# Layer 0's gate and up products as three float32r products of split weights and inputs, with the ternary pieces spread three per tile over four tiles

## The edit

Weights and inputs of layer 0's gate and up are each kept as a float32r high part and a float32r rest, and each block is summed from three products (high by high, high by rest, rest by high). ScalarE makes an input's high part and VectorE its rest, for each tile; VectorE makes both parts of the weights. The next input is turned behind block 1 instead of block 0. The ternary pieces stand three per tile in all four tiles, behind blocks 2, 4, 5 in tile 0 and 0, 2, 4 in the others. Their scratch moves from `vall_a` to `attn_a`, and some statistics and the second down weights move to later blocks.

```diff
-TERN_BY_TILE = TERN // (NTILE - 1)
-TURN_IN_AT = 0
+TERN_BY_TILE = TERN // NTILE
+TURN_IN_AT = [1, 0]
+PIECES = [[2, 4, 5]] + [[0, 2, 4]] * (NTILE - 1)
...
-            def group_sums(i):
+            def group_sums(i, turned):
                 pe.wait_ge(t_abs, i + 1)
-                pe.wait_ge(S[0]["f_hT"], CH * (i // TERN_BY_TILE + 2))
+                pe.wait_ge(S[0]["f_hT"], CH * turned)
...
-                    if L == 0:
-                        pe.wait_ge(s["f_hT"], CH * (n + 1))
-                    else:
-                        pe.wait_ge(s["hp_ready"], n + 1)
+                    pe.wait_ge(s["hp_ready"], n + 1)
                 for m in range(2):
                     for k in range(CH):
                         if L == 0:
-                            mm = pe.matmul(ps[:, bank + m, :], gu0[k][:, m, P * c:P * (c + 1)], hT[:, n % 2, k, :],
-                                           start=(k == 0), stop=(k == CH - 1))
+                            for i, (w, h) in enumerate(((gu_high, h_high), (gu_high, h_low), (gu_low, h_high))):
+                                mm = pe.matmul(ps[:, bank + m, :], w[k][:, m, P * c:P * (c + 1)], h[:, n % 2, k, :],
+                                               start=(k == 0 and i == 0), stop=(k == CH - 1 and i == 2))
...
-                        if c == TURN_IN_AT and n + 1 < NTILE:
+                        if c == TURN_IN_AT[L] and n + 1 < NTILE:
                             turn(s, "f", n + 1, lambda n, k: xn[:, n % 2, k, :])
                         if L == 0 and piece_at(n, c) is not None:
-                            group_sums(piece_at(n, c))
+                            group_sums(piece_at(n, c), min(n + 1 + (c >= TURN_IN_AT[0]), NTILE))
...
-                        if c == TURN_IN_AT + 1 and n + 1 < NTILE:
+                        if piece_at(n, c + 1) is not None:
+                            ternary_input(piece_at(n, c + 1))
+                        if c == TURN_IN_AT[L] + 1 and n + 1 < NTILE:
                             features(L, "f", n + 1, 2)
-                        if n == 0 and c in (TURN_IN_AT + 1, TURN_IN_AT + 2):
-                            ternary_input(c - TURN_IN_AT - 1)
-                        if piece_at(n, c) is not None and piece_at(n, c) + 2 < TERN:
-                            ternary_input(piece_at(n, c) + 2)
+                            hidden_high(L, n + 1)
...
                         for k_ in range(CH):
-                            ins = dve.tensor_scalar(gu0[k_].rearrange("p m n -> p (m n)"), graw[k_].rearrange("p m n -> p (m n)"),
-                                                    -128.0, None, ALU.add)
+                            if k_ == 0:
+                                dve.wait_ge(S[0]["vb"], 2 * UNITS)
+                            own.step(dve.tensor_scalar(gu_high[k_][:, :, :].rearrange("p m n -> p (m n)"),
+                                                       graw[k_].rearrange("p m n -> p (m n)"), -128.0, None, ALU.add))
+                        for k_ in range(CH):
+                            ins = dve.scalar_tensor_tensor(out=gu_low[k_][:, :, :].rearrange("p m n -> p (m n)"),
+                                                           in0=graw[k_].rearrange("p m n -> p (m n)"), scalar=-128.0,
+                                                           in1=gu_high[k_][:, :, :].rearrange("p m n -> p (m n)").bitcast(F32),
+                                                           op0=ALU.add, op1=ALU.subtract)
                         ins.then_inc(w_conv, 1)
...
                 statistics(EARLY)
+                if L == 0:
+                    hidden_low(0)
                 add_attention(s, OWN_UNIT)
...
+                            if c == DOWN_AT + 1 and n + 1 < NTILE:
+                                hidden_low(n + 1)
...
-                            if n == NTILE - 1 and c == DOWN_AT + 2:
+                            if n == NTILE - 1 and c == C0 - 1:
                                 next_statistics(n - 1)
```

More of the change, by code:

```diff
@@ L182 @@
 TERN = 12
-TERN_BY_TILE = TERN // (NTILE - 1)
-TURN_IN_AT = 0
+TERN_BY_TILE = TERN // NTILE
+TURN_IN_AT = [1, 0]
+PIECES = [[2, 4, 5]] + [[0, 2, 4]] * (NTILE - 1)
+assert all(len(p) == TERN_BY_TILE for p in PIECES)
 def piece_at(n, c):
-    first = C0 - TERN_BY_TILE
-    return TERN_BY_TILE * n + c - first if c >= first and n < NTILE - 1 else None
+    n, c = n + c // C0, c % C0
+    return TERN_BY_TILE * n + PIECES[n].index(c) if n < NTILE and c in PIECES[n] else None
 DOWN_AT = 2
@@ L253, in adaln_two_layers @@
         xres = sb("xres", [P, NT, D])
-        hT = sb("hT", [P, 2, CH, TILE])
+        hT_at, hT_a = arena("hT", 2 * CH * TILE)
+        hT = carve(hT_a, 0, [2, CH, TILE], F32)
         xn = sb("xn", [P, 2, KT, D])
@@ L267, in adaln_two_layers @@
         sgu = sb("sgu", [P, 2, C0])
-        w0 = sb("w0", [P, CH, 3 * D])
+        w0_at, w0_a = arena("w0", CH * 3 * D)
+        w0 = carve(w0_a, 0, [CH, 3 * D], F32)
         w1 = sb("w1", [P, CH, D + 2 * KV_HEADS * DK])
@@ L304, in adaln_two_layers @@
         raw1 = carve(ks_a, 0, [12, TILE], F32)
-        tsc = carve(vall_a, 0, [12, TILE], BF16)
+        tsc = carve(attn_a, 0, [12, TILE], BF16)
         tabs = carve(shared, 28672, [2, TILE], BF16)
-        above = carve(vall_a, 12288, [2, 2, TILE], BF16)
+        above = carve(attn_a, 12288, [2, 2, TILE], BF16)
         graw = [carve(qs_a, 24576 * k, [2, HP0], I32) for k in range(CH)]
         draw = carve(ks_a, 24576, [C0, D], I32)
-        gu0 = [carve(qs_a, 24576 * k, [2, HP0], F32) for k in range(CH)]
+        gu_high = [over(f"gu_high{k}", at, [2, HP0]) for k, at in enumerate((w0_at, vall_at))]
+        gu_low = [over(f"gu_low{k}", qs_at + 24576 * k, [2, HP0]) for k in range(CH)]
+        h_high = over("h_high", vall_at + 8 * HP0, [2, CH, TILE])
+        h_low = over("h_low", hT_at, [2, CH, TILE])
         wd0 = [carve(qs_a, 8 * HP0 + 10240 * b, [C0, D], F32) for b in range(B)]
@@ L599, in turn_ready @@
                 if ph == "f" and n >= 2 and s is S[0]:
-                    pe.wait_ge(t_scale, TERN_BY_TILE * (n - 1))
+                    pe.wait_ge(t_scale, TERN_BY_TILE * (n - 1) + 1)
             def project(L, n):
@@ L1001, in copy_out, with hidden_high @@
                 act.activation(accs[:, half, :], ps[:, 0, :], ACT.Copy).then_inc(s["ac"], 1)
-            def hidden_high(n):
-                s = S[1]
+            def hidden_high(L, n):
+                s = S[L]
                 act.wait_ge(s["f_hT"], CH * (n + 1))
                 if n >= 2:
-                    act.wait_ge(s["gu_mm"], gate_use(1, n - 2, C1 - 1) + 1)
-                act.activation(hp[:, 0, n % 2], hT[:, n % 2], ACT.Copy).then_inc(s["hp_hi"], 1)
+                    act.wait_ge(s["gu_mm"], gate_use(L, n - 2, [C0, C1][L] - 1) + 1)
+                act.activation(hp[:, 0, n % 2] if L else h_high[:, n % 2], hT[:, n % 2], ACT.Copy).then_inc(s["hp_hi"], 1)
             def gated_high(m):
@@ L1041, in silus @@
                             square(m - 1)
-                        if c == TURN_IN_AT + 1 and n + 1 < NTILE:
+                        if c == TURN_IN_AT[L] + 1 and n + 1 < NTILE:
                             features(L, "f", n + 1, 2)
-                            hidden_high(n + 1)
+                            hidden_high(L, n + 1)
                 if L and n == NTILE - 1:
@@ L1076, in _ @@
                 features(L, "f", 0, 2)
-                if L:
-                    hidden_high(0)
+                hidden_high(L, 0)
                 if L == 0:
@@ L1336, in hidden_low @@
                 def hidden_low(n):
+                    high, low = (hp[:, 0, n % 2], hp[:, 1, n % 2]) if L else (h_high[:, n % 2], h_low[:, n % 2])
                     dve.wait_ge(s["hp_hi"], n + 1)
-                    dve.tensor_tensor(hp[:, 1, n % 2], hT[:, n % 2], hp[:, 0, n % 2].bitcast(F32),
-                                      ALU.subtract).then_inc(s["hp_ready"], 1)
+                    dve.tensor_tensor(low, hT[:, n % 2], high.bitcast(F32), ALU.subtract).then_inc(s["hp_ready"], 1)
                 add_attention(s, EARLY)
@@ L1405, in _ @@
                                 normalise(s, "f", EARLY)
-                            if n == 1 and c == 0:
+                            if n == 1 and c == DOWN_AT:
                                 statistics(OWN_UNIT)
-                            if n == 1 and c == DOWN_AT:
                                 normalise(s, "f", OWN_UNIT)
+                            if n == 2 and c == DOWN_AT:
                                 down_weights(1)
```

## The computation

```python
def _qlinear(x, wq, scale):
    W = (wq.astype(jnp.float32) - ZERO_POINT) * scale[:, None]   # wq: 704 x 256, integers 0 to 31; ZERO_POINT 128
    return jnp.einsum('bsd,hd->bsh', x, W)
gate = jax.nn.silu(_qlinear(x, wq_gate, s_gate))
up = _qlinear(x, wq_up, s_up)
return _qlinear(gate * up, wq_down, s_down)
...
h = _layernorm(x, axis=-1) * (1 + cb) + sb
x = x + gb * _L0_ffn_ref(h, ...)
```

```python
scale = jnp.clip(jnp.mean(jnp.abs(w_g), axis=-1, keepdims=True), 1e-08, None)
q = jnp.clip(jnp.round(w_g / scale), -1, 1)
w_hat = (q * scale).reshape(w.shape)
return w + jax.lax.stop_gradient(w_hat - w)
```

## The kernel as it stood

| what | value |
|---|---|
| median of 3 runs | 963.13 us (961.71 to 964.68) |
| the profiled execution, its time and its span | 963.3 us, 961.6 us |
| TensorE busy over the span | 883.2 us (92%) |
| VectorE, ScalarE, GpSimd busy | 747.5, 479.4, 300.9 us |
| layer 0's gate and up on TensorE (L782), first and last start | 362.7 to 481.2 us |
| layer 0's gate and up, start to start of its weight loads | 0.43 us |
| granted TensorE clock from 440 to 520 us, and from 540 to 560 us | 1.00 and 0.50 |
| conversion of the gate and up weights on VectorE (L1294) | 352.25 to 354.27 us; the next division starts at 356.22 us |
| one ternary piece: VectorE (L1359, L1370, L1372); GpSimd (L1505 to L1508) | about 2.9 us; about 5.1 us |
| two gate weight products on GpSimd (L1498) | 2.5 us |

### Profiler output for the unedited kernel

How to read it: one execution, slowest core, us unless ns; L and a number is a source line. 1 busy time by engine, 2 the same in 40 slices (tenths; PEclk the granted TensorE clock), 3 DMA queues, 4 the chain that set the end, 5 groups by cost and what they waited for, 6 DMA issues and landing times. The chain is left out here.

```text
span 961.6 us, 17815 instructions
## 1 busy us (share of the span) xinstructions
PE 883.2 (92%) x5086; PEld 459.9 (48%) x5086; DVE 747.5 (78%) x1820; ACT 479.4 (50%) x702; POOL 300.9 (31%) x456
## 2 busy tenths in 40 slices
PE   5998999999999999999999489999999999878995
PEld 3662433333433655655664223443344334656775
DVE  6749898998898266977778799889889874677664
ACT  2540766666666454231144306666666666465542
POOL 1340132112221112765535501222112223144355
PEclk9985999999999799999998659999999999999998
DMA  8397542355310303010012512110111000000001
GB/s 311 90 202 127 67 62 36 40 67 66 49 18 1 105 32 122 1 44 1 0 42 64 113 29 43 44 36 15 37 42 42 1 2 1 1 0 19 5 22 44
DMA packets 44665, 49.12 MB, mean 51 GB/s; under 512 B 8242, under 2 KB 38082, under 8 KB 44354
## 3 DMA queue, kind: packets, MB, share of 16 engines
q1 hardware_dynamic: 44608, 48.41, 23.8%
HBM read 35.66 MB, written 12.33 MB: 50 GB/s over the span
## 5 line engine op out<-in xcount | busy, mean ns | idle before, releaser
L991 ACT ACTIVATE shared<-ps 128x1024 f32<-128x1024 f32 (+3 forms) x384 | 297.6, 811 | 178.7 <-PE ps L683 176.6
L667 PE MATMUL ps<-ks_a,qs_a 96*128 96x512 bf16 (+3 forms) x768 | 234.4, 356 | 22.9 <-ACT vall_a L977 9.8
L1536 POOL TENSOR_SCALAR_AFFINE_SELECT shared<-shared 128x256 f32<-128x256 f32 x256 | 102.7, 408 | 436.0 <-ACT shared L991 432.7
L1206 DVE TENSOR_REDUCE mraw<-ps 128x1 f32<-128x512 f32 (+2 forms) x352 | 227.7, 681 | 14.5 <-PE ps L667 6.4
L683 PE MATMUL ps<-qs_a,ks_a 99*128 99x512 bf16 (+3 forms) x768 | 182.3, 331 | 0.7 <-ACT shared L991 0.4
L667 PEld LDWEIGHTS ps<-ks_a,qs_a 96*128 96x128 bf16 x768 | 69.2, 100 | 200.7 <-DVE mraw L1206 95.4
L701 PE MATMUL ps<-shared,vbuf 128*32 128x512 f32 (+3 forms) x1536 | 164.3, 501 | 0.7
L1203 DVE CUSTOM_DVE_ANT_0 ps<-ps,causal 128x384 f32<-128x384 f32 (+1 forms) x256 | 152.5, 652 | 7.2 <-PE ps L667 5.1
L683 PEld LDWEIGHTS ps<-qs_a,ks_a 99*128 99x128 bf16 x768 | 65.7, 99 | 65.1 <-ACT shared L991 36.5
L782 PE MATMUL ps<-hT,qs_a 128*128 128x512 f32 x192 | 85.2, 592 | 0.0
L786 PE MATMUL ps<-hp,gu1r 128*128 128x512 f32 x256 | 64.2, 404 | 12.4 <-DVE qs_a L1456 12.2
(11 more groups left out here) (166 smaller groups left out, 1095.3 us busy)
## 6 DMA issues: line engine op xcount, KB each, us to landing
qs_a<-q_parts SPq DMA_DIRECT2D x96, 128.0 KB, 3.8
ks_a<-k_parts SPq DMA_DIRECT2D x48, 128.0 KB, 5.6
q_parts<-shared SPq DMA_DIRECT2D x16, 192.0 KB, 2.8
q_parts<-attn_a SPq DMA_DIRECT2D x16, 192.0 KB, 2.8
xres<-in_x SPq DMA_DIRECT2D x4, 512.0 KB, 8.3
ks_a<-in_guT SPq DMA_DIRECT2D x1, 2048.0 KB, 7.4
out<-xres SPq DMA_DIRECT2D x4, 512.0 KB, 3.0
k_parts<-shared SPq DMA_DIRECT2D x4, 384.0 KB, 7.0
```

The source lines that it names most:

```text
L667: mm = pe.matmul(ps[:, bank, n * j:n * (j + 1)], qs[0:M_ROW, slot, half, h, P * q:P * (q + 1)], ks[0:M_ROW, slot, 0 if L else h, at:at + n ...
L991: act.activation(prob[:, k % RING, 2 * pair:2 * pair + 2, 0:TILE - off], ps[:, 4 + 2 * pair:6 + 2 * pair, 0:TILE - off], ACT.Exp).then_inc ...
L1206: dve.tensor_reduce(mraw[:, int(kind == "tail"), heads[0]:heads[-1] + 1, half * KT + q], ps[:, bank, 0:m * len(heads)].rearrange("p (h k) ...
L1536: pool.affine_select(out=v, in_=v, compare_op=ALU.is_ge, fill=0.0, base=0, pattern=[[0, 2], [1, P]], channel_multiplier=-1).then_inc(s["dg ...
```

## Timing with the edit

The edit cost 0.72% of the run time.

The changed kernel takes 970.15 us (median of 6 runs, 969.23 to 973.85) against 963.22 us before (6 runs, 961.71 to 964.68): a ratio of 1.0072, 95% interval 1.0057 to 1.0086. It is slower by about 7 us. The profiled execution has a span of 968.0 us beside 961.6 us.

The account below looks back on a forecast made before the run. The prediction took TensorE to set the pace in layer 0's feed-forward. About 17 us removed stood against 19.5 us given back (3, 7, 2 and 7.5), giving 965 us, no change that counts, range 956 to 972 us.

Parts of the forecast that it names:

- Faster products: Layer 0's gate and up on TensorE: twelve float32r products take 2.73 us a block instead of 3.43, removing about 17 us.
- Making the high parts and rests of weights and first input: Start of layer 0's feed-forward: VectorE's weight passes end about 1.7 us late, the input split adds about 1.2: 3 us.
- TensorE's group sum of a ternary piece behind block 2: Layer 0's feed-forward: TensorE stands for one SiLU and two evacuations, with latency 2.4 us, in three tiles: 7 us.
- VectorE frees a PSUM bank late now and then: Layer 0's blocks: VectorE has a ternary piece's 2.9 us between two gate products at 2.73 us a block: 2 us.
- The late rotation: Layer 1's start: GpSimd's tail puts the rotation 7 to 8 us later against the last block; VectorE's add follows: 7.5 us.
- The way to slower: Layer 0's float32r products come at 0.24 us and all waits are additive: 970 us; slower by over 0.3% had chance 0.35.
- The way to faster: Layer 0's products at bare streaming, without VectorE's waits: 958 us; faster by over 0.3% had chance 0.28.

## Afterwards

### Why the range held, and which steps of the prediction missed

The prediction was 965 us, within 0.3%, in a range of 956 to 972 us. The kernel measured 970.15 us: inside the range, but slower by 0.72% (0.57 to 0.86), which had been given a chance of 0.35 beside 0.37 for no change that counts.

The main cause of the slowdown is GpSimd's tail behind the last block, which delays the start of layer 1 by way of VectorE. The last ternary piece now ends in the last tile, and the gate weight products (2.5 us) and the memset (5.2 us) follow it on GpSimd. Beside them VectorE's small statistics steps take up to 1.2 us instead of 0.16, and its normalise 5.16 us instead of 1.38. Layer 1's first rotation of queries, which GpSimd begins, starts 15.3 us behind the last block instead of 7.2. VectorE's add that releases layer 1's first values product on TensorE stands behind these steps in VectorE's own list; it comes 2.1 us later than before although the stage ended 5.7 us earlier, and TensorE stands 8.5 us there instead of 0.7. With the gate weight products and the memset put ahead of the last piece on GpSimd and nothing else changed, the kernel took 962.65 us, 7.5 us less and level with the kernel before (0.9995, 0.9985 to 1.0005); with the memset alone moved, 966.32 us. From the last block to the values product these kernels took 28.1 us (changed), 24.7 (memset moved), 22.8 (both moved) and 20.3 (before).

Point by point:

- Faster products, about 17 us off the path. Right in kind, a little large: a block takes 2.75 us instead of 3.43, and TensorE's busy time in the stage fell by 14.8 us. The Trainium skill's page TensorE: Matmul & The Clock Gate, section Back-to-back issue gap, gives about 216 ns at the full clock for the gap of an isolated product of 512 columns and about 131 ns for a sustained stream of weight loads and products. The measurement decides here: the pitch was 229 ns, with a weight load of 188 ns for each product.
- Making the high parts and rests of weights and first input, 3 us at the start. It was 2.1 us (first gate pass at 364.98 instead of 362.92 us).
- TensorE's group sum of a ternary piece behind block 2 waits until ScalarE has evacuated the next tile's input, 7 us. It was 6.5 us in three tiles. But these waits do not simply add to the rest: with the sum moved one block later they fell to 0.5 us and the kernel took 970.77 us, because VectorE then held the gate products for 4.5 us and the transposition of the next input for 1.9 us.
- VectorE frees a PSUM bank late now and then, 2 us. Only 0.6 us showed. VectorE may have caught up during the group sums' waits: with those gone it was 6.4 us, but that run also put the pieces closer together.
- The late rotation, behind GpSimd's last piece, products and memset, 7.5 us. From the last block to the values product there are 7.8 us more than before (28.1 instead of 20.3 us). The size is right, and it is the main cause, but the path was not the one forecast. GpSimd's queue alone would have let the rotation start 13.3 us behind the last block; it started at 15.3, behind VectorE's shuffle, because the memset and the products also slowed VectorE. That was not foreseen, though the kernel before shows it: there a VectorE step of 128x4 that otherwise takes 0.17 us took 5.24 us beside the same memset, at a place where nothing waited for it. The Trainium skill's page SBUF — State Buffer, section Who interferes with whom, says that a VectorE operation in a two-port mode, which it names tensor_scalar as able to enter, and a GpSimd operation exclude each other, the second waiting in full. The trace agrees: four normalisations took 5.16 us beside the memset and 1.38 us without it.

The sum of these terms came out in the first profile: 2.5 us of loss were forecast, and at the values product the kernel was 2.1 us behind. That is partly luck. The products saved 2.2 us less than forecast, and the parts, the group sums and VectorE's banks together cost 2.8 us less (9.2 instead of 12). In a second profile of the same kernel, with a granted clock of 0.84 and 0.83 in two stretches of the stage, it was 5.6 us behind at that point.

What the sum lacked is the clock. It has no term for it. Behind the idle 8.5 us the granted clock was 0.50, from the values product to the next projection it took 5.2 us instead of 2.7, and the kernel was 4.6 us behind at layer 1's attention. In the kernel with GpSimd's work put ahead and the group sum of block 2 one block later, the wait at that place was 0.9 us, and the values products took 2.00 us at a clock of 1.00; with GpSimd's work put ahead alone it was 3.2 us, and they took 3.36 us. The two spans differ by 6.4 us, so 1.8 us more were lost behind the start of layer 1's attention in the first profile; in the second, attention started 8.2 us late and the rest won 1.4 us back. No one wait is shown to cause that part.

The two ways out of the range's middle did not come as they were put. The way to slower, 970 us, has the right number by another path: it asked for 0.24 us a product, and the trace shows 0.229; the clock, which it did not have, made up the difference in part. The way to faster, 958 us, would by the prediction's own terms without VectorE's 2 us need about 0.207 us a product, which is an estimate from that sum; the trace shows 0.229.

### What to carry to other kernels

When work is spread towards the end of a stage, list what every engine still has to do behind the last piece, the short jobs that were always in its shadow included: here 2.5 us and 5.2 us of GpSimd came into the open. Put such jobs where that engine stands idle, and look at what the other engines do at that moment: the same memset held up nothing that was waited for in one place, and held VectorE's normalisations for 3.8 us in another and 5.0 us in a third. Look in the old trace for steps that already take far longer than their usual time beside such a job; they show the price before the change does. A wait taken out of a stage can come back on another engine, as the group sums' 6.5 us did here as 6.4 us of waits for VectorE.

### What the runs showed of the hardware

- GpSimd's memset of 32 partitions by 6144 words (5.2 us) held VectorE's normalise: four of them took 5.16 us instead of 1.38 us, and eight, in the kernel with the memset put ahead and the group sum one block later, 7.66 us instead of 2.68 us. In the kernel before, a VectorE step of 128x4 that takes 0.17 us elsewhere started 0.01 us behind the memset and ended 0.04 us behind it:

```profile
465.47 5.21 POOL L1551 MEMSET ks_a<- 32x6144 f32 x1
465.48 5.24 DVE L1091 TENSOR_SCALAR rstd<-rs_t 128x4 int32<-128x4 int32 x1
```

- VectorE's statistics steps of 128x4 in float32 took 0.16 us with GpSimd idle or in its memset, and up to 1.2 us beside GpSimd's steps of 128x512 on two inputs.
- VectorE's second limit of a ternary piece (L1384, 128x512 in bf16) took 0.68 us where GpSimd was idle and up to 1.66 us in the same kernel:

```profile
L1384 DVE SCALAR_TENSOR_TENSOR attn_a<-attn_a,gu x8: 676/686/1655, 378.5 to 430.9; 128x512 bf16<-128x512 bf16 x8
L1384 DVE SCALAR_TENSOR_TENSOR attn_a<-attn_a,wp x4: 679/682/685, 448.5 to 475.9; 128x512 bf16<-128x512 bf16 x4
```

  The row gives minimum, median and maximum in ns. The slow ones ran beside GpSimd's steps of the piece before; so did one of 1.63 us in the kernel with the memset put ahead and the group sum one block later (461.41 us).
- Two executions of the same kernel, within 0.4 us of each other in span, had their granted clock lowered in different stages.
